# An attention and mixture-of-experts layer on one core: opening block dissolved, three orders changed, mixture in one counted block, weight split and routing moved

## The diff under test

The opening block is gone: its work stands at the head of each engine's part of the attention block, with one semaphore for each load or step that someone needs, the loads in another order, and each weight split separately. Three orders change: the leading projections, the items beside the levels (with the VectorE's state steps put between the two parts of a merge, and the placing of the last levels before the items of that step), and the tail. The down and gate/up weights are split in pieces beside the attention (ScalarE the high parts in groups 2 to 13, GpSimd the low ones at its end, in the memory of the attention weights). The block before the mixture, the pair blocks with their loop, and the last block become one unrolled block whose semaphores count on. The routing is done in two batches: groups 0 to 3 in eleven parts in attention groups 8 to 13, groups 4 to 15 in eleven parts in mixture groups 1 and 2.

```diff
-                    for i, w in enumerate((Wq, Wk, Wv, Wa)):
-                        sp.dma_start(RAW[:, i, :], w).then_inc(load_w, 16)
...
-                    sp.wait_ge(load_c, LOADED * 16)
...
-                    pe.wait_ge(load_c, LOADED * 16)
-                    pe.wait_ge(s.xhat_ready, 1)
...
-                      (0, 2): [("k", 0, 3), ("q", 0, 2)],
-                      (0, 3): [("s", 0, 2), ("q", 0, 3)],
-                      (0, 4): [("f", -1, 1), ("s", 0, 3), ("v", 0, 0), ("x", -2, 0)],
+                      (0, 2): [("k", 0, 3), ("s", 0, 2), ("q", 0, 2)],
+                      (0, 3): [("q", 0, 3), ("s", 0, 3)],
+                      (0, 4): [("f", -1, 1), ("v", 0, 0), ("x", -2, 0)],
...
-            LEADING = [(kind, 0, n) for kind, n in (("k", 0), ("a", 0), ("k", 1), ("q", 0), ("s", 0), ("q", 1), ("s", 1), ("a", 1), ("a", 2), ("a", 3))]
+            LEADING = [(kind, 0, n) for kind, n in (("k", 0), ("a", 0), ("q", 0), ("k", 1), ("q", 1), ("s", 0), ("a", 1), ("s", 1))]
+            FOLLOWING = {(0, 0, 0): [("a", 0, 2)], (0, 0, 1): [("a", 0, 3)]}
...
+            def opening_tensor(pe):
+                pe.wait_ge(load_ident, 16)
+                pe.wait_ge(first.xhat_ready, 1)
+                for t in range(NT):
+                    last = nc.tensor.transpose(OB[1][:, t * P:(t + 1) * P], XHAT[:, t, :], ident[:, :])
+                last.then_inc(first.xt_done, 1)
+                pe.wait_ge(first.xl_ready, 1)
+                pe.wait_ge(first.w_low, 3)
+                pe.wait_ge(load_small, 32)
...
                         if l == NL - 1:
                             place(g, c, BLOCKS)
+                            place(g, c, l)
                         for it in plan[g, c, l]:
...
-                        if l == NL - 1:
-                            place(g, c, l)
...
+                        if c == l - 1 and 2 <= g < 2 + PREPARED:
...
+                            if t < FT:
+                                last = nc.scalar.activation(GUH[:, i, t * P:(t + 1) * P], by_unit(GUR, i)[:, t, :], ACT.Copy)
...
+                    low_gates(range(PREPARED // 2, PREPARED))
                     roots(pool, link, FED, s.x2_stat, NG - 1, s.x2_root)
+                    low_gates(range(PREPARED, 2 * PREPARED))
...
-                        if l < BLOCKS:
+                        if l == 1 and half(g, c):
+                            merge(g, c, l, lambda: states(g - 1 + c, 1 - c))
+                        elif l < BLOCKS:
                             merge(g, c, l)
...
-                        elif (c, l) == (0, 1) and g:
-                            states(g - 1, 1)
...
-                        elif (c, l) == (1, 1):
-                            states(g, 0)
...
+                    v.wait_ge(s.wdh_ready, 1)
+                    nc.vector.tensor_tensor(WDL[:, 0:NF - 1, :], WD[:, 0:NF - 1, :], WDH[:, 0:NF - 1, :].bitcast(F32), ALU.subtract)
...
-                                if f in (1, 3, 5, 7, 9):
-                                    route(link, f // 2, later, z.routed)
...
-            pair_block(0, 0, first=True)
-            with nc.Fori(0, (NG // 2 - 2) // 2) as b:
-                pair_block(b * 4 + 2, 1)
-                pair_block(b * 4 + 4, 0)
-            pair_block(NG - 2, 1, final=True)
...
+            ROUTED_AT = [(1, f) for f in (3, 5, 7, 9, 11, 13)] + [(2, f) for f in (1, 3, 5, 7, 9)]
...
+                    for n, (g, f) in enumerate(UNITS):
+                        hidden(n)
+                        if n >= LAG:
+                            down(n - LAG)
...
+                    for n in range(TOTAL - LAG, TOTAL):
+                        down(n)
+                    turn_output(pe, s, out_of(NG - 1), NG)
```

More of the change, by code:

```diff
@@ L43 @@
 TAIL = SF - 2 * P
[L44 removed]
+BATCH = 4 * NT
+PREPARED = 12
+CLOSED = NG * NT - BATCH
 LN_EPS, NORM_EPS = 1e-5, 1e-12
@@ L260, in build @@
         GUR = sbuf(top, "GUR", [P, 2, EF + SF])
-        WD = sbuf(top, "WD", [P, NF, D])
+        with ExitStack() as shared:
+            WD = sbuf(shared, "WD", [P, NF, D])
+        WDL = sbuf(top, "WDL", [P, NF, D], F32R)
         RANK = sbuf(top, "RANK", [P, E])
[L263 to L268, removed]
+        CH = sbuf(top, "CH", [P, BATCH, E], F32R)
+        W8S = sbuf(top, "W8S", [P, 4, BATCH, E])
+        R1S = sbuf(top, "R1S", [P, 4, BATCH, 1])
+        ROUTES = sbuf(top, "ROUTES", [P, NG * NT, 2 * E])
+        SELR = sbuf(top, "SELR", [2 * E, P])
+        SEL = sbuf(top, "SEL", [2 * E, P], F32R)
+        WHL = sbuf(top, "WHL", [P, 8, H * DH], F32R)
+        with ExitStack() as shared:
+            AL = sbuf(shared, "AL", [P, NP_, GT])
+        WDH = sbuf(top, "WDH", [P, NF, D], F32R)
+        SPARE = sbuf(top, "SPARE", [P, NP_ * GT - NF * D])
+        GUL = WHL[:, :, :].rearrange("p a d -> p (a d)")[:, 0:2 * (EF + SF)].rearrange("p (i c) -> p i c", i=2)
+        LMAX = W8S[:, 0, 0:2, :].rearrange("p t e -> p (t e)").unsqueeze(2)
         XTMP = sbuf(top, "XTMP", [P, GT])
@@ L337, in route @@
-            if part == 0:
+            elif part == 2:
+                tt(one, work, wide(aux), ALU.is_equal)
+                link(nc.vector.scalar_tensor_tensor(score, one, -2.0, r.logits, ALU.mult, ALU.add))
+            elif part == 3:
+                most(top2, score)
+                tt(work, score, wide(top2), ALU.is_equal)
+            elif part == 4:
+                tt(work, work, rank, ALU.mult)
+                most(aux, work)
+            elif part == 5:
+                tt(two, work, wide(aux), ALU.is_equal)
+                tt(two, two, wide(top2), ALU.mult)
+            elif part == 6:
+                tt(one, one, wide(top1), ALU.mult)
+                tt(one, one, two, ALU.add)
+            elif part == 7:
@@ new lines, in opening_pool, with opening_act, high @@
+            def opening_pool(pool):
+                link = Link(pool, first.plink)
+                nc.gpsimd.memset(HALF[:, :], -0.5).then_inc(first.half_ready, 1)
+                nc.gpsimd.memset(AT[:, :, :, :, :], 0.0).then_inc(first.cleared, 1)
+                nc.gpsimd.memset(AC[:, :, :, :, :], 0.0).then_inc(first.cleared, 1)
+                pool.wait_ge(first.half_ready, 1)
+                roots(pool, link, COMING, first.in_stat, 1, first.in_root)
+            def opening_act(act):
+                def high(n):
+                    i = HIGH_ORDER[n]
+                    act.wait_ge(load_weight[i], 16)
+                    nc.scalar.activation(WH[:, i, :], RAW[:, i, :], ACT.Copy).then_inc(first.w_high, 1)
+                act.wait_ge(first.half_ready, 1)
+                nc.scalar.activation(WARM[:, :], HALF[:, 0:1], ACT.Sigmoid)
+                for n in range(3):
+                    high(n)
+                act.wait_ge(first.in_root, 1)
+                apply(TWICE, lambda t: group_tile(0, t), lambda t: XHAT[:, t, :]).then_inc(first.xhat_ready, 1)
+                high(3)
+                act.wait_ge(load_gb, 32)
+                act.wait_ge(first.xt_done, 1)
+                nc.scalar.activation(XTMP[:, :], OB[1][:, :], ACT.Identity, scale=GB[:, 0:1], bias=GB[:, 1:2]).then_inc(first.xn_tmp, 1)
+                act.wait_ge(first.xn_tmp, 1)
+                nc.scalar.activation(XH[:, 0, :], XTMP[:, :], ACT.Copy).then_inc(first.xh_ready, 1)
+                act.wait_ge(load_small, 32)
@@ new lines, in opening_tensor, with opening_vector, low @@
+            def opening_tensor(pe):
[7 more added lines that the diff above has]
+                pe.wait_ge(load_small, 32)
+            def opening_vector(v):
+                link = Link(v, first.link)
+                def low(n):
+                    i = HIGH_ORDER[n]
+                    v.wait_ge(first.w_high, n + 1)
+                    nc.vector.tensor_tensor(WL[:, i, :], RAW[:, i, :], WH[:, i, :].bitcast(F32), ALU.subtract).then_inc(first.w_low, 1)
+                v.wait_ge(load_first, 16)
+                statistics(link, COMING, lambda t: group_tile(0, t), first.in_stat)
+                for n in range(3):
+                    low(n)
+                v.wait_ge(first.xh_ready, 1)
+                nc.vector.tensor_tensor(XL[:, 0, :], XTMP[:, :], XH[:, 0, :].bitcast(F32), ALU.subtract).then_inc(first.xl_ready, 1)
+                low(3)
+                v.wait_ge(load_next, 16)
+                statistics(link, COMING, tile_of(1), s.in_stat)
+                v.wait_ge(load_mask, 16)
+                v.wait_ge(first.cleared, 2)
@@ L587, in build, with _ @@
             with nc.Block() as block:
-                s = A[1]
+                @block.sync
+                def _(sp):
+                    opening_loads(sp)
                 @block.tensor
@@ L618, in project @@
                             toks = slice(n * P, (n + 1) * P)
+                            if g == 0 and n == 0:
+                                pe.wait_ge(first.w_low, 4)
                             last = split3(bank[:, :], XH[:, g % 2, toks], XL[:, g % 2, toks], WH[:, 2, :], WL[:, 2, :])
@@ L762, in take @@
```

(135 more changed lines are left out.)

646 lines of the change are left out of this document (248 added, 398 removed).

## The computation

```python
# x: (8, 1024, 128) float32
x = x + layernorm(attention(layernorm(x)))
x = x + layernorm(mixture(layernorm(x)))

def attention(x):               # 8 heads of 64, a scan over 1024 tokens
    xn = layernorm(x) * gamma + beta
    q, k, v = heads(xn @ Wq), heads(xn @ Wk), heads(xn @ Wv)
    alpha = sigmoid(heads(xn @ Wa + ba))
    k = k / max(norm(k), 1e-12)
    for t in tokens:
        S = alpha[t][..., None] * S + k[t][..., None] * v[t][..., None, :]
        o[t] = einsum('bhji,bhj->bhi', S, q[t])
    return o @ Wo + x

def mixture(x):                 # 8 experts of 176 columns, 2 chosen; one shared of 352
    scores = softmax(x @ gate_w.T)
    w, i = top_k(scores, 2); w = w / (w.sum(-1) + 1e-20) * 2.5
    y = sum over experts of combine * ((silu(x @ w_gate) * (x @ w_up)) @ w_down)
    return y + (silu(x @ sw_gate) * (x @ sw_up)) @ sw_down
```

## The kernel as it stood

| what | value |
|---|---|
| median of three runs | 1418.78 us |
| the profiled execution's own time | 1415.12 us |
| its span | 1413.3 us |
| TensorE matmul busy | 1291.6 us (91%) |
| VectorE busy | 1022.1 us (72%) |
| GpSimd busy | 847.4 us (60%) |
| ScalarE busy | 818.2 us (58%) |
| mean granted TensorE clock | 0.98 |

### One profiled run, no edit

How to read it: one execution, slowest core, us unless ns; L and a number is a source line. 1 busy time by engine, 2 the same in 40 slices (tenths; PEclk the granted TensorE clock), 3 DMA queues, 4 the chain that set the end, 5 groups by cost and what they waited for, 6 DMA issues and landing times. The chain is left out here.

```text
span 1413.3 us, 49286 instructions
## 1 busy us (share of the span) xinstructions
PE 1291.6 (91%) x20656; PEld 1028.8 (73%) x20656; DVE 1022.1 (72%) x2161; ACT 818.2 (58%) x1512; POOL 847.4 (60%) x934
## 2 busy tenths in 40 slices
PE   1899999999999999999999967799999999999997
PEld 0688777877877787777778755567777777777775
DVE  0698879788887978988888968666665656555564
ACT  2456566566656566565656553456566666665564
POOL 2655575566457556645755635367666767676675
PEclk9899999999999999999999978999999999999998
DMA  8000000000000000000000000000000000000000
GB/s 221 20 4 3 3 3 3 4 3 3 3 4 3 3 3 3 3 3 3 3 4 3 4 2 1 0 9 8 8 8 8 7 7 7 7 15 7 7 8 16
DMA packets 17687, 15.56 MB, mean 11 GB/s; under 512 B 2784, under 2 KB 14928, under 8 KB 17488
## 3 DMA queue, kind: packets, MB, share of 16 engines
q1 hardware_dynamic: 17488, 12.65, 3.2%
HBM read 8.45 MB, written 4.19 MB: 9 GB/s over the span
## 5 line engine op out<-in xcount | busy, mean ns | idle before, releaser
L1316 POOL TENSOR_TENSOR HGL<-HG,HGH 128x512 fp32r<-128x512 f32 x224 | 289.8, 1298 | 175.9 <-ACT HGH L1261 173.6
L922 DVE TENSOR_TENSOR Z<-Z,TT 128x512 f32<-128x512 f32 x384 | 286.6, 786 | 79.1 <-PE L L679 58.6
L1352 DVE TENSOR_TENSOR TU<-SG,U 128x512 f32<-128x512 f32 x176 | 119.8, 681 | 146.6 <-PE U L292 81.3
L1268 ACT ACTIVATE SG<-G 128x512 f32<-128x512 f32 x224 | 133.1, 594 | 116.9 <-PE G L292 116.9
L1261 ACT ACTIVATE HGH<-HG 128x512 fp32r<-128x512 f32 x224 | 140.8, 629 | 60.8 <-DVE HG L1356 56.6
L859 POOL TENSOR_TENSOR Z<-Z,AL 128x512 f32<-128x512 f32 x64 | 88.7, 1396 | 65.2 <-ACT Z L763 34.2
L757 ACT ACTIVATE Z<-PJ 128x512 f32<-128x512 f32 x64 | 38.4, 600 | 150.6 <-PE PJ L292 150.6
L1356 DVE TENSOR_TENSOR HG<-TU,C 128x512 f32<-128x512 f32 x176 | 120.9, 687 | 6.1
L290 PE MATMUL PJ<-XH,WL 128*128 128x512 f32 x192 | 94.7, 493 | 32.6 <-PEq L477 17.0
L676 PEld LDWEIGHTS L<-Z 64*64 64x64 f32 x6144 | 100.4, 136 | 28.7 <-issue 15.6
L421 POOL TENSOR_SCALAR VAR<-MVA 128x4 f32<-128x4 f32 x47 | 25.2, 535 | 153.4 <-DVE MVA L409 151.2
(11 more groups left out here) (187 smaller groups left out, 3178.4 us busy)
## 6 DMA issues: line engine op xcount, KB each, us to landing
out<-X SPq DMA_DIRECT2D x16, 256.0 KB, 2.3
GUR<-in_L_ffn_w_gate SPq DMA_DIRECT2D x1, 704.0 KB, 17.8
GUR<-in_L_ffn_w_up SPq DMA_DIRECT2D x1, 704.0 KB, 7.0
WD<-in_L_ffn_w_down SPq DMA_DIRECT2D x1, 704.0 KB, 6.6
X<-in_L_attn_x SPq DMA_DIRECT2D x1, 256.0 KB, 3.1
Z<-in_L_attn_Wq SPq DMA_DIRECT2D x1, 256.0 KB, 3.3
Z<-in_L_attn_Wk SPq DMA_DIRECT2D x1, 256.0 KB, 3.9
Z<-in_L_attn_Wv SPq DMA_DIRECT2D x1, 256.0 KB, 4.2
```

The source lines that it names most:

```text
L922: nc.vector.tensor_tensor(z, z, run, ALU.mult).then_inc(s.up, 1)
L1268: nc.scalar.activation(SG[0:rows, n % 2, :], G[n % 2][0:rows, :], ACT.Silu).then_inc(s.silu_done, 1)
L1316: nc.gpsimd.tensor_tensor(HGL[0:rows, n % RING, :], HG[0:rows, n % RING, :], HGH[0:rows, n % RING, :].bitcast(F32), ALU.subtract).then_inc ...
L1352: nc.vector.tensor_tensor(TU[:, n % 2, :], SG[:, n % 2, :], U[n % 2][:, :], ALU.mult).then_inc(s.tu_done, 1)
```

## On the chip

Run time went down by 4.9%.

The changed kernel took 1350.13 us (median of four runs, 1346.2 to 1354.74) against 1418.2 us before. The ratio is 0.951, with a 95% interval from 0.9466 to 0.9555: it is faster by about 5%. The profiled execution took 1354.74 us and has a span of 1353.0 us.

What follows compares the result with a forecast made beforehand. TensorE was taken to bound the kernel, through its idle time and time at the lower clock. Terms of 19 + 13 + 23 + 9 = 64 us off 1418.8 gave about 1355 us, between 1335 and 1380.

Steps and rivals of the forecast that it cites:

- Opening: Kernel start: the first projection no longer waits for the queue's last load and comes at about 15 us; 19 us gained.
- the shorter list of projections: Kernel start: a shorter leading list of projections, counted together with the earlier first projection in the 19 us.
- Attention: Attention groups: new orders act on waits for state steps (14.1 us) and copied keys (8.6 us); 13 of 22.7 us gained.
- Passage and routing: Between attention and mixture: preparation block goes, routing is spread over two groups; 11, 3 and 9 us, 23 in all.
- the small term is the clock: Passage, 800 to 860 us, where TensorE ran at a clock of 0.77: 3 us counted for the clock.
- Mixture: Mixture: 8.1 us of idle TensorE in 350 us, nearly all at block ends; 9 us gained over the whole mixture.
- The way to the other side: Attention: routing and weight pieces add 2 us per half group to the TensorE-VectorE chain, GpSimd's pieces delay its end; some 1425 us.

## Review

### Why the prediction was right, and where it was wrong

The forecast was 1355 us, 64 us less than before; measured were 1350.1 us, 68 less. The main cause of the gain is that TensorE no longer stands still where all engines had to meet or where VectorE had a lump of work, and runs less of the work between attention and mixture at the lower clock; the products themselves did not change. With one part at a time put back as it was, the stages that it touches grew by 17.5 us for a block end behind the opening, by 19.0 for the routing in its old batches, by 16.0 for the block ends in the mixture, by 11.3 for the weights split in a block of their own between attention and mixture (the passage), and by 4.1 for the old orders in the attention. With 1.6 us for the reordered loads that is 69.5 of the 70.6 us between the spans of the kernel before and the fastest execution of the changed one.

- **Opening, forecast 19 us: right, save for one step.** The argument was that the first projection waited for the queue to issue its last load, and not for data. The projection moved from 32.67 to 13.80 us, and with one block end put back it came at 31.04 us. The step that does not hold is the shorter list of projections, from which the last 1 to 2 of the 19 us were to come: two projections only moved into group 0, and the time from the first projection to the start of group 1 was 57.4 us before and 57.1 and 55.4 after, 56.8 to 59.6 in kernels with another part put back. The projection came earlier by 19 us without it, at 13.8 us where 15 had been put.
- **Attention, forecast 13 us: wrong.** The step that failed was to take 22.7 us of named waits (state steps, copied keys) as time and count more than half of it as gained. The twelve regular groups went from 595.0 to 591.7 us, and with the old orders alone put back they took 595.0 again: the orders were worth 3.3 us there, and lost 1.1 in group 1. The two waits went away, but the wait for the values grew from 6.9 to 14.6 us and two others, for key squares and gates, took their place, 31.3 us in all. The reason given for counting only 13, that weight pieces and routing would eat the rest, does not explain the miss: without the pieces the groups took 591.1 us, and allowing for one group at a lower clock in that run the pieces cost 3 us at most; with the routing of one group in the attention instead of four they took 595.5 us, which is no less.
- **Passage and routing, forecast 23 us: right in kind, 5 too small, and the small term is the clock.** Two windows were read as 11 us for the block and 9 for the routing, both idle time, and 3 for the clock. From the start of the last attention group to the first down product of the second mixture group the kernel took 132.8 us before and 104.5 and 104.4 in two executions after, 28 less. TensorE's idle time in it fell from 29.9 us to 10.7 and 12.5, so by 17 to 19 us, near the 20 counted. Its busy time fell from 103.0 us to 93.8 and 91.9 for the same products, so by 9 to 11 us where 3 were counted, while the granted clock rose from 0.83 to 0.90 and 0.95 in the passage and from 0.90 to 1.00 in the mixture group. With the old batches of the routing alone put back the kernel took 19.0 us more by medians, and this stretch 124.3 us, 21.2 idle and 103.1 busy, at 0.80 and 0.93: about 9 us of idle time, as forecast, and 11 of busy time, which the forecast had not tied to the routing. That the batches bring the lower clock about, and not that one execution, is likely but not shown.
- **Mixture, forecast 9 us: right place, half the size.** Twelve groups gave 14.3 us and the two before them 3.4. The forecast took idle time for lost time, 8.1 us in 350. With blocks of two groups put back, unrolled and without the loop, the twelve groups took 391.5 us of the 393.0 before, and the two before them 70.3 of 70.5; the block ends thus cost 16.0 us and the loop at most some 1.5. Of the twelve groups' difference 7.7 us was idle time, and 6.6 was counted as busy.
- **The way to the other side** (routing and pieces put 2 us on the chain between TensorE and VectorE in each half group) did not come: the twelve groups that carry them took 48.8 to 49.6 us in an execution at full clock, against 49.3 to 49.8 before. Its sum was also short of the 1425 us it named: 2 us in 24 half groups are 48 us, 1403 us in all, and the wait for GpSimd's pieces at the end of the attention, which had to be the other 22, was given no price. TensorE's wait there was 1.5 us.

Three misjudged terms, 10 us too much in the attention, 5 too little at the passage and 9 too little in the mixture, partly cancel; the total was nearer than the reasons, and that much of it is luck.

### What to carry to other kernels

Look for places where all engines meet, and ask what each of them truly needs there: a queue that is still issuing loads for later (17.5 us), or three products that could run behind the next units (2.1 us at each of six block ends), cost more than any order inside a stage. Side work in small pieces, away from other side work, can be all but free: VectorE was busy for 36.32 of 40 us beside a TensorE that was idle for 1.2. Read the busy time of a stretch too, and its clock, since the passage lost as much there as the block or the routing cost in waiting. And do not book the named waits of a nearly full engine as gain: undo the order alone and compare the length of the stage, because a wait that is taken away often comes back under another name.

### What the runs showed of the hardware

- Stretches at TensorE's lower level (1.2 GHz, half of the upper) came and went between executions of one and the same kernel. Mean granted clocks of the changed kernel ran from 0.983 (1354.74 us) to 0.993 (1344.49 us). In the first profile group 14 had a clock of 0.93 and took 53.0 us after a regular group of 48.8, in the second 1.00 and 49.3, with TensorE as busy in both (46.5 of 49 us). The Trainium skill, "TensorE: Matmul & The Clock Gate", section "What's actually happening", says that how many products run cold varies between runs of the same kernel; this case agrees, and also deep inside a busy stage and not only at the start. The clock is not all of the 10 us between runs: at a mean of 0.989 the changed kernel took 1346.2, 1350.4 and 1352.98 us.
- A single load, of the gate weights with 704 KB in one instruction, held the queue for 10.77 us, and for 10.59 to 11.89 us in the eight profiles, while the equally large load of the up weights took 0.44 us to issue two loads later, and 0.43 to 1.49 us in the eight. Why the first takes so long was not tried.
